# Copies of f issued by three engines, and the offset and sampling stages reordered

### Which function is being tuned?

```python
# block 3 (L2): 5x5 and dilated 3x3 depthwise convolutions with weights made from the input
f = relu(einsum('oc,nchw->nohw', conv_w, x) + conv_b)
g = relu(x.mean(axis=(2, 3)) @ conv_w.T + conv_b)
w_dyn = (conv_k_w * (g[:, :, None] * conv_kernel_w + conv_kernel_b) + conv_k_b).reshape(N, 16, 5, 5)
w_atr = (conv_k2_w * (g[:, :, None] * conv_kernel2_w + conv_kernel2_b) + conv_k2_b).reshape(N, 16, 3, 3)
out = depthwise_per_sample(f, w_dyn, adap_b, dilation=1, pad=2)
out_atr = depthwise_per_sample(f, w_atr, atrous_b, dilation=2, pad=2)
y = concat([fuse_w @ out + fuse_b, fuse_w @ out_atr + fuse_b], axis=1)
...
# block 4 (L3): a gate sampled at learned positions from two maps of each sample
catmap = concat([x.max(axis=1), x.mean(axis=1)], axis=1)
off = conv3x3(catmap, w_off) + b_off                    # (32, 9, 2, 56, 56)
py, px = ys + ki - 1 + off[:, :, 0], xs + kj - 1 + off[:, :, 1]
vals = bilinear_gather(catmap, py, px)                  # (32, 2, 9, 56, 56)
conv = einsum('bckhw,ock->bohw', vals, w_def) + b_def
return x * sigmoid(batch_norm(conv))

x = x + block(group_norm(x))                            # four times, one for each block
```

### What does the change do?

The 16 early and the 16 late copies of f are each divided as 6 for SyncE, 5 for ScalarE and 5 for GpSimd, in the orders of `SHARE_SP`, `SHARE_ACT` and `SHARE_POOL` (sample, copy; copy k lies in partitions 16k to 16k + 15). GpSimd issues its ones between two of its `rstd` instructions, with semaphores of its own. In `offsets`, the nine loads of every group are divided between SyncE and ScalarE, the small inputs go first, `place_of` is one DMA in place of seven, and every group has an offset buffer of its own (`off`), of which three lie in loaded maps of earlier groups. In `sampling`, the range ends are computed one tap further ahead and later in a tap, and the drain behind the seam copy is dropped.

```diff
 F_EARLY = 4
+SHARE_SP = [(0, 0), (0, 1), (0, 2), (0, 3), (0, 4), (0, 5)]
+SHARE_ACT = [(1, 4), (1, 5), (1, 6), (1, 7), (1, 0)]
+NFC = len(SHARE_SP) + len(SHARE_ACT)
+SHARE_POOL = [(1, 2), (1, 3), (1, 1), (0, 6), (0, 7)]
...
 OFFC = 18
+TAPS_A, TAPS_B = [0, 1, 2, 3, 4], [8, 7, 6, 5]
 WX, WY = 4, 6
...
         s_fc = [sem(f"f_copies_moved{n}") for n in range(2)]
+        s_fp = [sem(f"f_copies_moved_by_gpsimd{n}") for n in range(2)]
         s_sb = sem("diagonal_sums_ready")
...
-        def shifted_copies(engine, s, late):
+        def shifted_copies(engine, share, late, signal):
             split = (2 + F_EARLY * ROWS) * FW
-            for n in range(len(COPIES)):
-                k = (n + 4 * s) % len(COPIES)
+            for s, k in share:
                 sy, sx = COPIES[k]
...
                 lo, hi = (split, FW * FW) if late else (by, split)
-                engine.dma_start(f_both[q, s, lo - by:hi - by], f_stage[s][q, lo:hi]).then_inc(s_fc[late], 16)
+                engine.dma_start(f_both[q, s, lo - by:hi - by], f_stage[s][q, lo:hi]).then_inc(signal[late], 16)
...
                     sp.wait_ge(s_fe, at(i, NCH, NCH if late else F_EARLY))
-                    shifted_copies(sp, 0, late)
+                    shifted_copies(sp, SHARE_SP, late, s_fc)
...
                     inverse_deviation("x2", i)
+                    for late in (False, True):
+                        pool.wait_ge(s_fe, at(i, NCH, NCH if late else F_EARLY))
+                        shifted_copies(pool, SHARE_POOL, late, s_fp)
                     if i + 1 < pairs:
...
                             act.wait_ge(s_fe, at(i, NCH, c + 1))
-                            shifted_copies(act, 1, c + 1 == NCH)
+                            shifted_copies(act, SHARE_ACT, c + 1 == NCH, s_fc)
...
                     if one:
-                        dve.wait_ge(s_fc[1], at(i, 16 * 2 * len(COPIES), 16 * 2 * len(COPIES)))
+                        dve.wait_ge(s_fc[1], at(i, 16 * NFC, 16 * NFC))
+                        dve.wait_ge(s_fp[1], at(i, 16 * len(SHARE_POOL), 16 * len(SHARE_POOL)))
                         corner_sums()
...
                         pe.wait_ge(s_fe, at(i, NCH, F_EARLY))
-                        pe.wait_ge(s_fc[0], at(i, 16 * 2 * len(COPIES), 16 * 2 * len(COPIES)))
+                        pe.wait_ge(s_fc[0], at(i, 16 * NFC, 16 * NFC))
+                        pe.wait_ge(s_fp[0], at(i, 16 * len(SHARE_POOL), 16 * len(SHARE_POOL)))
                     if c == F_EARLY - 1:
                         pe.wait_ge(s_fe, at(i, NCH, NCH))
-                        pe.wait_ge(s_fc[1], at(i, 16 * 2 * len(COPIES), 16 * 2 * len(COPIES)))
+                        pe.wait_ge(s_fc[1], at(i, 16 * NFC, 16 * NFC))
+                        pe.wait_ge(s_fp[1], at(i, 16 * len(SHARE_POOL), 16 * len(SHARE_POOL)))
                     if c >= 2:
...
         im = [ctx.enter_context(nc.sbuf_tensor(f"im{n}", [K, H * MW], F32)) for n in range(NG_OFF)]
-        off = [ctx.enter_context(nc.sbuf_tensor(f"off{n}", [M, HW], F32)) for n in range(2)]
+        off = [ctx.enter_context(nc.sbuf_tensor(f"off{n}", [M, HW], F32))[:, :] for n in range(2)]
+        off += [t[:, 0:HW] for t in im[:-2]]
         low = ctx.enter_context(nc.sbuf_tensor("low_bound", [M, HW], F32))
...
         s_cl = sem("offsets_bounded")
-        s_st = [sem(f"offsets_stored{n}") for n in range(2)]
+        s_st = [sem(f"offsets_stored{n}") for n in range(NG_OFF)]
...
-        def load(engine, g):
+        def load(engine, g, taps):
             src = cat_dram[firsts[g]:firsts[g] + QN].rearrange("n m r c -> (n m) (r c)")
-            for tap in range(9):
+            for tap in taps:
                 first = tap // 3 * MW + tap % 3
...
             def _(sp):
-                load(sp, 0)
-                sp.dma_start(w[:, :], a["w_off"]).then_inc(s_w, 16)
                 sp.dma_start(b[:, :], a["b_off"]).then_inc(s_w, 16)
-                for n in range(QN):
-                    sp.dma_start(place_of[n * OFFC:(n + 1) * OFFC, :],
-                                 a["gvec"][0:1, 21:21 + OFFC].rearrange("a b -> b a")).then_inc(s_w, 16)
+                here = a["gvec"]
+                sp.dma_start(place_of[:, :], bass.AP(tensor=here.tensor, offset=21, ap=[[0, QN], [1, OFFC], [1, 1]]))\
+                  .then_inc(s_w, 16)
+                load(sp, 0, TAPS_A)
+                load(sp, 1, TAPS_A)
                 here = a["base"]
...
                 for g in range(2, NG_OFF):
-                    load(sp, g)
+                    load(sp, g, TAPS_A)
                 sp.wait_ge(s_z, 1)
...
             def _(pe):
-                pe.wait_ge(s_w, 16 * (2 + QN))
+                pe.wait_ge(s_w, 16 * 3)
                 shifted = [t[:, :].rearrange("p (r c) -> p r c", c=MW)[:, :, 0:W] for t in im]
...
             def _(act):
-                load(act, 1)
-                act.wait_ge(s_w, 16 * (2 + QN))
+                act.dma_start(w[:, :], a["w_off"]).then_inc(s_w, 16)
+                for g in range(NG_OFF):
+                    load(act, g, TAPS_B)
+                act.wait_ge(s_w, 16 * 3)
                 nc.scalar.activation(b[:, :], b[:, :], ACT.Identity, bias=place_of[:, :])
...
                     act.dma_start(off_dram[firsts[g] + new:firsts[g] + QN].rearrange("n c f -> (n c) f"),
-                                  off[g % 2][new * OFFC:, :]).then_inc(s_st[g % 2], 16)
+                                  off[g][new * OFFC:, :]).then_inc(s_st[g], 16)
                 for g in range(NG_OFF):
-                    if g >= 2:
-                        act.wait_ge(s_st[g % 2], 16 * (g // 2))
                     for c in range(NCH):
...
                         act.wait_ge(s_cv, n + 1)
-                        nc.scalar.activation(off[g % 2][:, cols(c)], pq[n % 8][:, 0:CH], ACT.Identity,
+                        nc.scalar.activation(off[g][:, cols(c)], pq[n % 8][:, 0:CH], ACT.Identity,
                                              bias=b[:, :]).then_inc(s_of, 1)
...
                 store(NG_OFF - 1)
-                for n in range(2):
-                    act.wait_ge(s_st[n], 16 * len(range(n, NG_OFF, 2)))
+                for n in range(NG_OFF):
+                    act.wait_ge(s_st[n], 16)
...
                     for c in range(NCH):
-                        here = off[g % 2][:, cols(c)]
+                        here = off[g][:, cols(c)]
                         dve.wait_ge(s_of, g * NCH + c + 1)
...
-                pool.drain().then_inc(s_held, 1)
+                for k in range(2):
+                    pool.drain().then_inc(s_held, 1)
                 pool.wait_ge(s_ve, 1)
...
                     pe.wait_ge(s_end, k + 1)
+                    if k > 0:
+                        pe.wait_ge(s_lim, k)
                     nc.tensor.transpose(pt[0:4, 0:P], ends[:, :], ident[:, :]).then_inc(s_lt, 1)
...
                 ends_back(0)
+                ends_back(1)
                 pe.wait_ge(s_m, 16 * 2 * STRIPS)
...
                         chunk(rows, rows.stop - rows.start, i % LATE)
-                        if i == 1:
-                            ends_back(k)
                     for n in [*range(1, LATE), 0]:
...
                         chunk(slice(r, r + ROWS), ROWS, n)
-                ends_back(TAPS)
+                    ends_back(k + 1)
+                ends_back(TAPS + 1)
...
                 for k in range(3):
-                    v.memset(slot3[:, k:k + 1], (k + 1) % 3)
+                    v.memset(slot3[:, k:k + 1], (k + 2) % 3)
                 v.memset(one[:, :], 1.0)
...
                 limits(1)
+                dve.wait_ge(s_held, 2)
+                range_ends(1)
                 for h in range(2):
...
                         odd = dve.value_load(parity[0:1, bass.ds(k, 1)], min_val=0, max_val=1)
-                        dve.wait_ge(s_held, k + 2)
-                        range_ends(bass.ds(after, 1))
                         top = RB + H
...
+                        dve.wait_ge(s_held, k + 3)
+                        range_ends(bass.ds(after, 1))
                         dve.wait_ge(s_hat, NHAT * k + NHAT)
...
                         v.tensor_copy(centre[:, EARLY_ROWS:, :].rearrange("p (n r) c -> p n r c", n=LATE),
-                                      pi[:, :, 0:CH].rearrange("p n (r c) -> p n r c", c=W))
-                        dve.drain().then_inc(s_seam, 1)
+                                      pi[:, :, 0:CH].rearrange("p n (r c) -> p n r c", c=W)).then_inc(s_seam, 1)
...
                 v.memset(mean_of, 1 / P)
```

### What does the profiler show before the change?

How to read it: one execution, slowest core, us unless ns; L and a number is a source line. 1 busy time by engine, 2 the same in 40 slices (tenths; PEclk the granted TensorE clock), 3 DMA queues, 4 the chain that set the end, 5 groups by cost and what they waited for, 6 DMA issues and landing times. The chain is left out here.

```text
span 4422.1 us, 79670 instructions
## 1 busy us (share of the span) xinstructions
PE 3601.9 (81%) x31951; PEld 1514.1 (34%) x31951; DVE 3299.8 (75%) x4298; ACT 1317.4 (30%) x2222; POOL 1529.2 (35%) x995
## 2 busy tenths in 40 slices
PE   4999999999998999898989898989899953444413
PEld 2434343434343434343434343434343421112200
DVE  3969696969696969696969696969695944777764
ACT  1323232323232323232323232323232301534428
POOL 2626262626262626262626262525262210000000
PEclk9999999999999999999999999999999976666655
DMA  2020202020202020202020202020202038100119
GB/s 54 22 54 22 54 22 55 22 55 22 55 22 54 22 55 22 55 22 54 22 54 22 55 22 55 21 55 21 55 11 51 11 61 166 37 16 15 52 49 384
DMA packets 103461, 218.45 MB, mean 49 GB/s; under 512 B 46727, under 2 KB 84103, under 8 KB 95327
## 3 DMA queue, kind: packets, MB, share of 16 engines
q1 hardware_dynamic: 89237, 173.59, 14.8%
q10 hardware_dynamic: 13760, 38.94, 5.0%
HBM read 74.13 MB, written 60.87 MB: 31 GB/s over the span
## 5 line engine op out<-in xcount | busy, mean ns | idle before, releaser
L1051 DVE TENSOR_TENSOR prods<-pb,windows 128x896 f32<-128x896 f32 x1792 | 1835.5, 1084 | 131.0 <-PE pb L1286 108.9
L1308 PE MATMUL po<-prods,w 64*64 64x448 f32 x14784 | 1755.6, 544 | 15.4 <-ACT taken L781 7.4
L1286 PE MATMUL pb<-parts,sel_p 64*64 64x448 bf16 x7168 | 794.3, 369 | 60.1 <-DVE prods L1051 56.7
L1308 PEld LDWEIGHTS po<-prods,w 64*64 64x64 f32 x14784 | 645.6, 135 | 342.1 <-issue 148.1
L645 POOL TENSOR_SCALAR x_bin<-x_in,bin_s,bin_t 64x784 bf16<-64x784 f32 x240 | 715.9, 2983 | 46.6 <-issue 46.6
L1286 PEld LDWEIGHTS pb<-parts,sel_p 64*64 64x64 bf16 x7168 | 233.6, 105 | 876.5 <-DVE prods L1051 711.4
L781 ACT ACTIVATE taken<-po 64x448 f32<-64x448 f32 x224 | 120.7, 539 | 1065.7 <-PE po L1308 1064.4
L1381 PE MATMUL po<-prods,wdyn 128*64 128x448 f32 x1792 | 353.8, 545 | 15.9 <-DVE x_cur L996 8.0
L654 POOL TENSOR_TENSOR rest<-hat 64x448 f32<-64x448 f32 x112 | 127.5, 1138 | 536.5 <-ACT hat L740 536.5
L1228 PE MATMUL po<-x_bin,w 128*64 128x448 bf16 x2880 | 285.7, 354 | 0.0
L1242 PE MATMUL po<-windows,w 128*32 128x448 f32 x2016 | 279.7, 555 | 5.0 <-DVE windows L923 4.0
(11 more groups left out here) (178 smaller groups left out, 4018.0 us busy)
## 6 DMA issues: line engine op xcount, KB each, us to landing
x_in<-in_x SPq DMA_DIRECT2D x112, 224.0 KB, 2.7
x_scratch<-x_cur SPq DMA_DIRECT2D x16, 1568.0 KB, 5.1
out<-y SPq DMA_DIRECT2D x16, 1568.0 KB, 17.7
front<-x_scratch SPq DMA_DIRECT2D x12, 1568.0 KB, 13.3
prods<-windows ACTq DMA_DIRECT2D x128, 97.5 KB, 7.3
prods<-windows SPq DMA_DIRECT2D x128, 97.5 KB, 7.6
parts<-high SPq DMA_DIRECT2D x448, 14.0 KB, 1.8
parts<-mid SPq DMA_DIRECT2D x448, 14.0 KB, 1.8
```

What stands on the lines that cost most here:

```text
L1051: v.tensor_tensor(duo_slots(c, t).rearrange("p h (r c) -> p h r c", c=W), pb2[(i * BC + c * NDUO + t) % 2][:, :, 0:CH] .rearrange("p h (r ...
L1286: last = mm(bank(i, n, place(t, half))[s * C:(s + 1) * C, :], sel_p[rows_of, 8 * s + t % 8, :], parts[number % 2][rows_of, t // 8, :], sta ...
L1308: last = mm(po[s != half][half * C:(half + 1) * C, 0:CH], w1[rows_of, k, :], at_q, start=q == half, stop=q == NGROUPS - 1)
```

### How fast was the old version?

| what | before |
|---|---|
| time, median of 3 runs (lowest to highest) | 4425.0 us (4424.11 to 4434.22) |
| the profiled execution's own time / its span | 4423.86 us / 4422.1 us |
| mean granted clock of TensorE, share of full | 0.911 |
| busy: PE, DVE, ACT, POOL | 3601.9, 3299.8, 1317.4, 1529.2 us |
| the 16 pairs | to about 3635 us |
| offsets | 3635.7 to 3763.6 us |
| sampling, with the gate's preparation | from 3763.6 us |

### Did it help?

The edit cost 0.68% of the run time.

The change made the kernel slower. Its median is 4455.9 us of six runs (4445.8 to 4464.1) beside 4424.6 us of six runs of the kernel before (4419.1 to 4434.2): a ratio of 1.0068, with a 95% interval of 1.0050 to 1.0087. The forecast was 4361 us. The profiled execution took 4464.07 us, with a span of 4462.3 us and a mean granted clock of 0.906; it is the slowest of the six, 8 us over their median, so the trace may overstate the loss by some us.

A forecast was written before the change was run, and what follows sets the result against it. TensorE was taken to set the pace between pairs and VectorE the end in the sampling. Gains of 15 (pairs) + 4 (last pair) + 18 (offsets) + 27 (sampling) = 64 us gave 4361 us, range 4325 to 4405.

The forecast's parts named there:

- The step that failed: Between two pairs: five ScalarE copies at 0.95 us each free ScalarE 2.9 us sooner, ending TensorE's 1.33 us gap.
- the 1.0 us: Between pairs: gain forecast for each of 15 pairs from copies landing earlier, 15 us in all.
- Three queues land the copies sooner: Copies of f: three queues in different partition groups land them earlier; 4 us gained in the last pair's 6.05 us wait.
- The reason given: Copies of f: three queues should land them earlier, since two keep the DMA engines full.
- The rival: Pairs: GpSimd's issues at 3.5 us each delay x1's rstd, 15 pairs lose 84 us, 4464 us; chance of slower 0.09.
- The offset stage: Behind the pairs: waits of 43.2 us for place_of and 40.0 us for stores go; phase ends only 18 us earlier.
- The sampling: Range ends run in VectorE's seam-copy idle time: 3.9 us off each of eight taps, less 3.9 at the start, 27 us.
- two side terms: Sampling: loop's end partly hidden under the copy by dropping the drain, and four register loads becoming visible; taken as equal.

### Why was the prediction wrong?

**The main cause.** Between two pairs, TensorE needs ScalarE to evacuate f chunk 4 before it can make f chunk 6, and ScalarE can do so only when its early copies of f are issued. The change gave ScalarE five of them to issue in place of eight, but let GpSimd's five transfers run beside them, and those five issues then took 10.98 us where eight had taken 7.60 us (in one middle pair; on the mean of 15, 10.2 beside 7.7 us). TensorE's idle time there grew from 1.33 to 4.72 us (4.0 beside 1.4 us), the clock that it was granted fell in it, and a pair took 225.35 us in place of 220.45 us, 73 us over 15 periods. With the copies given back to SyncE and ScalarE, eight each, and all else of the change kept, the kernel took 4396.5 us in place of 4455.9 us, and a pair 221.3 us.

**The step that failed** was "with five copies, at 0.95 us each, ScalarE is free 2.9 us sooner and that gap goes": the idle time of TensorE behind ScalarE's issues was to vanish. The price of one issue was taken from a trace in which only two queues were issuing, and was carried over as if it belonged to the instruction. It belonged to what was under way: the same five issues, as the first of eight, took 4.8 us on the mean in the kernel before; they took 4.8 us when SyncE carried GpSimd's share, 4.9 us when GpSimd's copies were cut to 32 elements (in as many packets), 4.8 us when GpSimd only began behind them, and 11.0 us with GpSimd's full copies beside them. The forecast had 1.0 us gained in each pair; 4.9 us were lost, 4.0 of them by the division of the copies.

Nor was the 1.0 us there for the taking once the issues were short. With SyncE carrying GpSimd's share the idle time was gone, but TensorE then waited 1.6 us on the mean for copies ahead of block 3; with GpSimd beginning behind ScalarE it waited 1.8 us. A pair took 221.7 and 221.5 us, beside 221.3 us with eight and eight. So the landing of the copies takes the place of ScalarE's issues as soon as these get shorter.

That the hold explains the loss was tried by itself: ScalarE held by small activations for 3.4 us more (11.3 in place of 7.9 us), with no copy of GpSimd, cost 4.8 us a pair. It costs more than its length because the matmuls behind the idle time run at a lower granted clock, 0.82 there, which added 1.6 us in the pair looked at; in the changed kernel it was 0.79 in place of 1.00, and 2.0 us.

The Trainium skill, "DMA: Bandwidth & Descriptors", section "Issuing engines are not separate DMA queues", says that transfers started by ScalarE, SyncE and GpSimd run on the same 16 DMA engines, and that "Initiating DMAs on multiple engines concurrently will only save the time on the sequencer it takes to initiate the DMA". The first half agrees with the runs: ScalarE's issues stretch with the bytes that GpSimd's copies move, 18.13 MB beside 0.34 MB. The second does not hold here with three queues, and the measurement decides: ScalarE's sequencer was held longer, 11.0 us for five issues beside 7.6 us for eight.

**Three queues land the copies sooner: right in direction, and not worth what was forecast.** In the last pair the wait for copies fell from 6.05 to 1.08 us, but the idle time behind ScalarE's issues grew from 7.91 to 11.07 us; from the first issue to block 3 it took 15.1 us in place of 16.9. The last pair gained 1.7 us where 4 were forecast. The reason given, that two queues already keep the DMA engines full, speaks against an earlier landing rather than for it. The engines were full indeed: around the middle pair's idle time their busy share was 1.05 before, and it was 0.89 with three queues.

**The rival was named with the wrong mechanism.** The way to 4464 us was to be slow issues by GpSimd, 3.5 us each, that delay the next rstd (the inverse deviation, which GpSimd computes for VectorE's normalisation). GpSimd issued at 0.5 us each and was idle for 9.7 us when the rstd was due; with eight copies on GpSimd and none on ScalarE the kernel took 4386.5 us. That its figure lies near the measured time is chance.

**The offset stage: waits gone as forecast, size wrong.** 4.4 us were gained where 18 were forecast. TensorE's wait for `place_of` (43.2 us) and ScalarE's for stores (40.0 us) are gone, and with them VectorE's work behind the arrival of `low_bound` became shorter, 54.5 us to the end of the stage in place of 76.5. But `low_bound` itself arrived 68.9 us into the stage in place of 51.4 us, which the forecast left out: 22 us gained, 17.5 us lost. Before, 18 map loads had been issued ahead of it; now it is 23, and 29 by its own last issue. That this is why it arrives later was not tried. In the experiments the stage took 115 to 120 us, so 8 to 13 us were gained there: in all six it took 51.5 to 51.6 us from that arrival to the end, and what varied was the arrival, 63.6 to 67.9 us into the stage.

**The sampling: mechanism right, size nearly.** 32.8 us were gained where 27 were forecast, and 31.6 to 32.3 us in the experiments. Range ends put ahead of the branches of the far rows fill VectorE's idle time at the seam copy (which puts the next tap's image in place); it fell from 31.0 to 5.5 us; another 3.9 us came where VectorE had waited for the transposed range ends (4.4 to 0.5 us). The assumption that two side terms cancel, a loop's end hidden under the copy and register loads that become visible, fits the rows: the idle time before the limits is 38.0 us for eight taps, beside 37.6 us before the range ends. Neither term was measured alone.

**The sum.** Forecast: 15 + 4 + 18 + 27 = 64 us gained. Profiled: 73.4 us lost in the 15 periods, 1.7, 4.4 and 32.8 us gained, and 5.9 us more in the gate stage, where the code is the same; the span grew by 40.2 us, the median of the runs by 31.4 us. Of the 73.4 us, 13 were lost as well with the copies back at eight and eight, so they are not the division's.

**What stays open.** Why bytes of GpSimd's queue stretch the issues of SyncE's and ScalarE's queues more than bytes of these queues do themselves was not settled: two queues had issued all 16 early copies 7.6 us after the first, and with GpSimd the sixteenth was out after 11.0 us only. That it hangs on the moment and on the bytes is shown; the mechanism is not. SyncE's issues are stretched too: its six took 10.5 us on the mean of the pairs, and its eight took 9.5 us with none on ScalarE, beside 7.1 us before. Nor was it tried whether other partition groups for GpSimd would make it milder.

### What carries over to other kernels?

The time that an engine spends on issuing a DMA is not a constant of the instruction; it is read in the mix of transfers that will be under way, and a third issuing queue changes that mix for the other two. Fewer issues on an engine with urgent work are no gain by themselves: dividing the copies three ways lost 59 us over eight and eight, and five on ScalarE with eleven on SyncE gained nothing (4399.8 beside 4396.5 us). Moving all of ScalarE's copies to an engine that is idle at that time gained 10 us (4386.5 beside 4396.5 us, four runs each, with ranges of 4380.0 to 4393.3 and 4393.0 to 4404.1), although the last pair waited longer for them. An idle time on TensorE of some microseconds is priced with the matmuls behind it.

### What did the runs show of the hardware?

- A copy's issue on ScalarE's queue (16 partitions, 120 to 128 KB) took 0.93 us on the mean with two queues at work and 2.0 us beside GpSimd's transfers, the longest 4.7 us. An issue by GpSimd took 0.50 us on the mean, for whole copies as for 32 elements of a partition.
- Ahead of the normalisation of each pair TensorE idles 3.2 to 3.6 us before. In the kernels with the changes behind the pairs it is 3.2 to 3.8 us, but 3.8 to 4.6 us in every third pair; the cause of that is open. The 36 matmuls behind it take 3.60 us or about 5.28 us before, and in the others also 4.9 to 6.6 us. Before, 5 of 15 pairs had the short time; with eight and eight copies, 2 of 15. At 1.7 us each that is about 5 us, and the longer idle time is about 4 us more: most of the 13 us by which the 15 pairs of that run took longer than before's with the same copies. Why a change behind the pairs should move either was not found.
